# Row maximum as one float32r row of Q, placed by one DMA, in a kernel whose steps stand at places read from tables with four knots a layer

### What does this kernel compute?

```
def block(x, c):                      # layers 0, 2 and 3; 16 heads of 9 channels
    sh1, sc1, g1, sh2, sc2, g2 = split(silu(c) @ w_mod + b_mod, 6)
    q, k, v = heads((ln(x) * (1 + sc1) + sh1) @ w_qkv + b_qkv)   # layer 0 also normalises q and k
    p = softmax(q @ k.T / 3)          # 32 x 16 matrices of 128 x 128
    x = x + g1 * (merge(p @ v) @ w_proj + b_proj)
    h = ln(x) * (1 + sc2) + sh2
    return x + g2 * mlp(h)            # layer 3: the two best of 4 experts, by gates
def rotate(x, c):                     # layer 1
    U = qr(P)[0]; R = expm(skew(silu(c) @ W.T + b))
    return x + ((x @ U) @ R - x @ U) @ U.T
```

### What does the change do?

The reduce `mx` writes float32r itself, and `mq` is gone with its tile MQ and its semaphore. `mt` transposes MX, 16 columns in place of 32; `me` copies 16 partitions in place of 32; `md` is one DMA in place of two; `s2` contracts over 28 rows in place of 29, and KT has ones in one row. The tables have four numbers a layer, read by straight lines between them; the MLP's groups have a place each (START "mlp 0", "mlp 2", "mlp 3", eight numbers each). All numbers of the tables are new. One line of a table is shown:

```
-TILE = {"qkv": (-1.104, -0.853, -0.202, -1.18, -0.148, -0.788), "v": (-4.307, -1.466, 0.809, 6.198, 5.953, 3.338),
+TILE = {"qkv": ((-5.466, -1.008, -0.77, -1.631), (0.165, -0.711, -1.242, -0.624), (0.144, 1.05, 1.448, -8.014)),
...
     def lean(pos, l, part):
-        return pos[2 * l] + (pos[2 * l + 1] - pos[2 * l]) * part
+        x = part * (len(pos[l]) - 1)
+        k = min(int(x), len(pos[l]) - 2)
+        return pos[l][k] + (pos[l][k + 1] - pos[l][k]) * (x - k)
...
-        p = max(n_pos(l * B + G * g + 3) + START["mlp last" if g == NG - 1 else "mlp"][l], free)
-        free = p + START["mlp step"][l]
+        p = n_pos(l * B + G * g + 3) + START[f"mlp {LAY[l]}"][g]
...
-        MX = [sb(f"MX{i}", [128, NH]) for i in range(2)]
-        MQ = [sb(f"MQ{i}", [128, 2 * NH], F32R) for i in range(2)]
-        MS = [sb(f"MS{i}", [2 * NH, 128], F32R) for i in range(2)]
+        MX = [sb(f"MX{i}", [128, NH], F32R) for i in range(2)]
+        MS = [sb(f"MS{i}", [NH, 128], F32R) for i in range(2)]
...
                 elif stage == "md":
                     n = i[0]
                     w.wait_ge(*at("me", n))
-                    for part in range(2):
-                        e.dma_start(QT[n % NT][27 + part:128:32, :, :].bitcast(F32), MS[n % 2][NH * part:NH * part + NH, :].bitcast(
-                            F32)).then_inc(SEM[f"d_mr{n % 2}"], 16)
+                    e.dma_start(QT[n % NT][27:128:32, :, :].bitcast(F32), MS[n % 2][:, :].bitcast(F32)).then_inc(SEM[f"d_mr{n % 2}"], 16)
...
-                elif stage == "mq":
-                    n = i[0]
-                    f, q = MX[n % 2], MQ[n % 2]
-                    w.wait_ge(*at("mx", n))
-                    if n >= 2:
-                        w.wait_ge(*at("mt", n - 2))
-                    link(e.tensor_copy(q[:, 0:NH], f[:, :]))
-                    after()
-                    e.tensor_tensor(q[:, NH:2 * NH], f[:, :], q[:, 0:NH].bitcast(F32), ALU.subtract).then_inc(SEM["mq"], 1)
...
                 elif stage == "mt":
-                    w.wait_ge(*at("mq", n))
-                    e.transpose(bk[0:2 * NH, 0:128], MQ[n % 2][:, :].bitcast(F32), eye[:, :]).then_inc(SEM["mt"], 1)
+                    w.wait_ge(*at("mx", n))
+                    e.transpose(bk[0:NH, 0:128], MX[n % 2][:, :].bitcast(F32), eye[:, :]).then_inc(SEM["mt"], 1)
...
                 elif stage == "s2":
                     n = i[0]
                     bk = take(stage, i)
-                    w.wait_ge(f"d_mr{n % 2}", 32 * (n // 2 + 1))
+                    w.wait_ge(f"d_mr{n % 2}", 16 * (n // 2 + 1))
                     for h in range(NH):
                         j, r = divmod(h, 4)
-                        c, q = 512 * r + 128 * j, slice(32 * r, 32 * r + 29)
+                        c, q = 512 * r + 128 * j, slice(32 * r, 32 * r + 28)
```

More of the change, by code:

```diff
@@ L430 @@
-STEP = {"mxt": (1.28, 0.78, 0.736), "up": (0.342, 0.242, 0.093), "dn": (1.955, 2.35, 0.075), "expert": (-7.345, -18.869, 0.902)}
-START = {"layer 2": 4.15, "layer 3": 6.311, "mlp": (2.572, 1.587, 3.868), "mlp last": (-2.1, 2.954, 4.013),
-         "mlp step": (4.104, -0.409, -0.003), "rot": 3.148, "rot step": 0.695, "qr": -0.383, "qr step": 0.364, "e1": -8.21,
-         "e1 step": 1.443, "e2": 11.622, "e3": -2.368, "e5": 0.271, "e6": 2.35, "sq": 7.23, "sq step": 1.437, "q1": 1.092,
-         "q2": -3.295, "switch": 0.477, "lend": -0.24, "mod 0": 0.304, "mod 2": 2.02, "mod 3": 2.807, "gates": -9.168,
-         "piece": -0.651, "wq 0": -13.098, "wf 0": -0.205, "wf step": 0.714, "wq 2": 8.148, "wf 2": -1.922, "wq 3": 0.415,
-         "x": -10.312, "x step": 0.066, "qr early": 1.295}
+PAIR = {"ln": ((13.674, 4.188, 0.829, -3.487), (8.04, 5.722, 4.595, -1.265), (7.832, 4.504, -3.625, 24.496)),
[6 rows of a table added]
@@ L439, in order @@
+EXPERT = {"up": ((-2.548, 1.082, -1.488, -4.458), (-3.187, -1.857, -4.663, -9.309), (-2.058, 0.389, 1.32, 1.625)),
[4 rows of a table added]
+STEP = {"mxt": (1.195, 0.198, 0.512), "up": (0.022, 0.327, 0.138), "dn": (2.29, 2.271, 0.272),
+        "expert": (-7.345, -18.869, 0.899)}
+START = {"layer 2": 4.355, "layer 3": 6.716, "rot": 6.218, "rot step": 0.743, "qr": -0.443, "qr step": 0.366,
[7 rows of a table added]
 def order():
@@ L491, in order @@
             put(p + lean(pos, l, n % B / (B - 1)), name, n)
-    free = 0.0
     for m in range(NM):
         l, g = divmod(m, NG)
-        p = max(n_pos(l * B + G * g + 3) + START["mlp last" if g == NG - 1 else "mlp"][l], free)
-        free = p + START["mlp step"][l]
+        p = n_pos(l * B + G * g + 3) + START[f"mlp {LAY[l]}"][g]
         group, expert = ({k: lean(v, l, g / (NG - 1)) for k, v in d.items()} for d in (GROUP, EXPERT))
@@ L562, in order @@
         put(START["sq"] + START["sq step"] * S_SQ + 0.1 * n, "ef", n)
-    return {(stage, i): pos for pos, _, stage, i in sorted(at)}
+    return {(stage, i): round(pos, 4) for pos, _, stage, i in sorted(at)}
 class Waits:
@@ L943, in gpsimd_program @@
                 w.wait_ge("z_misc", NVA + k + 1)
-                e.memset(stack(k, 1)[:, :, 27:29].bitcast(F32), 1.0).then_inc(SEM["z_qk"], 1)
+                e.memset(stack(k, 1)[:, :, 27:28].bitcast(F32), 1.0).then_inc(SEM["z_qk"], 1)
             e.memset(XHA[:], 0.0).then_inc(SEM["z_pool"], 1)
@@ L1131, in scalar_program @@
                     if n >= 2:
-                        w.wait_ge(f"d_mr{n % 2}", 32 * (n // 2))
-                    e.copy(MS[n % 2][:, :], bank["mt", i][0:2 * NH, 0:128]).then_inc(SEM["me"], 1)
+                        w.wait_ge(f"d_mr{n % 2}", 16 * (n // 2))
+                    e.copy(MS[n % 2][:, :], bank["mt", i][0:NH, 0:128]).then_inc(SEM["me"], 1)
                 elif stage == "ex":
@@ L1430, in vector_program @@
                     if n >= 2:
[L1431 removed]
+                        w.wait_ge(*at("mt", n - 2))
                     e.tensor_reduce(MX[n % 2][:, :], bank["s1", i][:, :].rearrange("p (h k) -> p h k", h=NH), AX.X, ALU.max,
                                     negate=True).then_inc(SEM["mx"], 1)
[L1434 to L1442 removed]
                 elif stage == "on":
```

18 lines of the change are left out of this document (7 added, 11 removed), and 60 rows, old and new, of tables (EXPERT, PAIR, START, TILE).

### What did one profiled run look like?

One profiled execution on the slowest core, in us unless ns is written; L12 is line 12 of the kernel. 1 busy time (PEld: TensorE's weight loads), 2 busy tenths in 40 slices (PEclk: granted clock), 3 DMA queues, 4 the chain that ended last, 5 costly groups with the idle time before them and its releaser, 6 DMA issues.

```text
span 3964.2 us, 35778 instructions
## 1 busy us (share of the span) xinstructions
PE 3944.8 (100%) x13172; PEld 2720.7 (69%) x13172; DVE 937.7 (24%) x2757; ACT 932.6 (24%) x1786; POOL 620.4 (16%) x734
## 2 busy tenths in 40 slices
PE   9999999999999999999999999999999999999999
PEld 7367666666776557766666666776767777777777
DVE  2323223232322223322222232111212111211000
ACT  1222233223222122222222222122222222222010
POOL 2222223323221001011111112001010101010110
DMA  2110000000000011000000000000000000000000
GB/s 65 36 28 16 14 19 17 19 14 14 22 15 21 5 32 48 24 21 24 23 21 23 24 24 20 15 7 20 7 18 9 17 11 16 11 15 12 12 6 3
DMA packets 98066, 76.11 MB, mean 19 GB/s; under 512 B 25536, under 2 KB 83179, under 8 KB 97766
## 3 DMA queue, kind: packets, MB, share of 16 engines
q1 hardware_dynamic: 97894, 73.83, 6.6%
HBM read 43.27 MB, written 28.95 MB: 18 GB/s over the span
## 4 chain that ended last, share of the span: by engine, by line
PE 99%; ACT 0%; issue 0%; DVE 0%; DMA 0%; POOLq 0%; POOL 0%; SPq 0%; DVEq 0%
PE p_B L1681 24%; PE p_B L1815 22%; PE p_B L1687 8%; PE p_B L1770 7%; PE p_B L1934 4%; PE p_S L1747 4%; PE p_S L1761 4%; PE p_B L1693 3%; PE p_S L1681 2%; PE p_S L1693 2%; PE p_B L1779 2%; PE p_B L1780 2%; PE p_S L1770 1%; PE p_B L1858 1%; PE p_B L1720 1%; PE p_B L1721 1%
## 5 line engine op out<-in xcount | busy, mean ns | idle before, releaser
L1815 PE MATMUL p_B<-s_pC,s_H 128*128 128x144 f32 x1880 | 892.7, 745 | 0.0
L1815 PEld LDWEIGHTS p_B<-s_pC,s_H 128*128 128x128 f32 x1880 | 773.4, 454 | 101.7 <-issue 17.6
L1687 PE MATMUL p_B<-s_eye,s_QK 128*128 128x128 f32 x760 | 338.3, 659 | 0.1
L1432 DVE TENSOR_REDUCE s_MX<-p_S 128x16 f32<-128x2048 f32 x96 | 219.9, 2290 | 345.4 <-PE p_S L1747 345.4
L1192 ACT ACTIVATE s_H<-p_B,s_pC 128x512 f32<-128x512 f32 x198 | 136.0, 687 | 640.0 <-PE p_B L1681 640.0
L1770 PE MATMUL p_B<-s_Pm,s_VA 128*32 128x128 f32 x2624 | 276.5, 647 | 0.0
L1687 PEld LDWEIGHTS p_B<-s_eye,s_QK 128*128 128x128 f32 x760 | 174.9, 241 | 116.6 <-issue 64.7
L1141 ACT ACTIVATE s_Pm<-p_S 128x2048 f32<-128x2048 f32 x96 | 180.2, 1877 | 275.6 <-PE p_S L1761 275.3
L1681 PE MATMUL p_B<-s_XMh,s_WFh 128*128 128x512 f32 x198 | 230.2, 1162 | 0.8 <-ACT s_H L1192 0.8
L1770 PEld LDWEIGHTS p_B<-s_Pm,s_VA 128*32 128x32 f32 x2624 | 150.3, 185 | 103.4 <-issue 71.1
L1681 PE MATMUL p_B<-s_XMs,s_WFs 80*128 80x512 f32 x198 | 220.3, 1112 | 0.0
(11 more groups left out here) (330 smaller groups left out, 4963.6 us busy)
## 6 DMA issues: line engine op xcount, KB each, us to landing
heads<-s_OT SPq DMA_DIRECT2D x96, 256.0 KB, 2.0
s_GM<-gates SPq DMA_DIRECT2D x48, 144.0 KB, 3.2
s_GA<-gates SPq DMA_DIRECT2D x96, 72.0 KB, 2.9
s_OC<-heads SPq DMA_DIRECT2D x192, 36.0 KB
s_RB<-sums SPq DMA_DIRECT2D x192, 36.0 KB
s_QT<-s_MS SPq DMA_DIRECT2D x192, 8.0 KB
s_SG<-in_main SPq DMA_DIRECT2D x33, 72.0 KB, 2.0
out<-s_X SPq DMA_DIRECT2D x8, 288.0 KB, 3.6
```

Of the source, the lines that this page charges most:

```text
L1432: e.tensor_reduce(MX[n % 2][:, :], bank["s1", i][:, :].rearrange("p (h k) -> p h k", h=NH), AX.X, ALU.max, negate=True).then_inc(SEM["mx"], 1)
L1687: r = e.transpose(bk[:, 128 * j:128 * j + 128], QK[n % NQK][:, c:c + 128].bitcast(F32), eye[:, :])
L1815: ins = e.matmul(bk[:, 256 * i2:256 * i2 + C], hb[0:n, c, 128 * t:128 * t + 128], w2[l][0:n, 5 * x + c, :], start=(c == 0), stop=(c == 4))
```

### How fast was the old version?

| | |
|---|---|
| time, median of 3 runs | 1346.28 us (1345.57 to 1349.48) |
| span of the profiled execution | 3964.2 us (no time of its own is given beside the span) |
| PE busy in it | 3944.8 us |
| DVE busy | 937.7 us |
| ACT busy | 932.6 us |
| POOL busy | 620.4 us |
| granted TensorE clock | 1.000 in the mean |

### What happened to the run time?

Change in run time: -1.2%.

The changed kernel took 1327.82 us, median of 4 runs (1326.48 to 1331.69), beside 1345.92 us of the kernel before (4 runs, 1336.0 to 1349.48). The ratio is 0.9884, 95% interval 0.9838 to 0.9931: 1.2% faster. Repeated later it was 1327.6 us (6 runs) against 1344.5, 0.9881 (0.9839 to 0.9924). The forecast was 1322 us, and 6 us off is within its range; two of its terms were nevertheless wrong, in opposite directions.

A forecast was written before the change was run, and what follows sets the result against it. The prediction took VectorE, 85% busy, as the fullest visible engine in layers 0 to 2, and PE as what is left in layer 3. It summed 13 + 0 + 0 + 2.6 + 8.4 = 24 us off 1346.3: 1322 us, range 1296 to 1352.

The forecast's parts named there:

- mean factor of 0.340: Whole kernel: timed run over recorded span, 1346.28 / 3964.2, used to scale PE's durations and the stretches to a timed run.
- The split of the maximum: VectorE, each tile: cast and subtraction removed, 39.7 us in all; half of 26.5 us in layers 0 to 2 counted, 13 us.
- The chain at 0: From the reduce to `s2`: shorter by 0.414 us and one 0.556 us issue a tile, hidden by other work, counted 0.
- The text's own sign against it: Chain term is wrong if a kernel with old split and new places is 20 us or more slower than the new one.
- The second DMA at 0: SP's queue: 53 us of issues go, hidden behind other work, counted 0; 53 us over 96 tiles was the upper bound.
- Table loads: ScalarE: 72 loads in place of 82, 12.8 us; two in the first 64 tiles count 2.6 us, the other eight 0.
- Places and fillers: PE, layers 0 to 2: 56 fewer fillers, gaps used for work worth up to 16.7 us; half counted, 8.4 us.
- the places' term is wrong: Holds if old places without the split give all the gain, or new places with the split are slower than before.
- The text's sign for the sum: Whole kernel: the timed run falls by two to three times what ScalarE and fillers alone give (11 us).
- full relief: Rival: VectorE limits layers 0 to 2, so 26.5, 2.6 and 16.7 us all come off; 46 us, 1300 us; chance 0.25.
- the wait behind `s1`: Rival: PE waits for the reduce before `mt`, some 0.4 us a tile, 38 us in all; 1360 us; chance 0.13.
- PE is the limit: Rival: PE fills the timed run, freed VectorE and ScalarE time is hidden; gain 0 to 4 us, 1344 us; chance 0.12.

The follow-up runs named there:

- old list: The kernel before, with its order of all steps and banks held fixed; with the split 1345.92 us, with the split taken out 1326.22 us.
- new list: The changed kernel, with its order of all steps and banks held fixed; without the split 1327.82 us, with the split put back 1350.88 us.
- VectorE load: Changed kernel, order fixed, with the split's cast and subtraction run on VectorE behind each reduce; result unread, `mt` waits for the reduce alone: 1350.61 us.
- the two kernels with the split in the chain: Changed kernel, order fixed, split put back and `mt` waiting for it: with two DMAs and 29 rows 1350.88 us, with one DMA and 28 rows 1356.88 us.
- old list, no split: Kernel before, order and banks fixed, only the split taken out (float32r reduce, no MQ instructions, one DMA, 28 rows): 1326.22 us, ratio 0.9894.

### Why was the prediction right, and where not?

*What bounds the kernel.* "The recording stretches PE's instructions" was wrong. The mean factor of 0.340 then hid what matters: PE's transposes of Q and K fell from 659 to 287 ns, a factor of 0.44. PE is the fullest engine, 93%, also in the first 440 us (399.96 us against VectorE's 348.33). Nor do all stretches shrink alike: before reaches its 64th reduce at 811 us, not near 759, and VectorE is busy for 77% up to there and 57% behind, not 85% and 50%. The next span was 1326.4, not 3915; VectorE's busy time, 894 for 902, and the 112 records came as stated; ScalarE's, 886 for 920, carried the stretched execution's 932.6, and its fall of 12 was the predicted 13. The Trainium skill, "Perfetto Trace Analysis", section "Engine Utilization", expects at least one engine near full use: PE's 93% agrees, as far as busy time is a measure of use. What the rival drew from it, that a freed VectorE is then hidden, does not hold, as a full PE still idles 86 to 89 us and its pace follows these gaps.

*The split of the maximum* was forecast at 13 us and measured 15 in the old list, 23 in the new. The mechanism, VectorE's occupancy, is shown for the new list by "VectorE load", which costs 23 with no change to the chain; for the old list it is argued from that. Two things were mis-sized. In the new list the loss in layers 0 to 2 is some 20 of the 26.5 us, not half of them (in the old list, 11 us, the half is about right); and layer 3 is not 0 but 3 to 7. "VectorE is idle half of the time there" was a mean that says nothing on whether it is late when PE needs it. Missing in the working was the second price of a wait, the clock: by the mean clocks of the runs, about 1198 / 0.958 - 1198 / 0.966 = 10 of the 23 us, and, with 0.970 over the 33 runs of before in that comparison, 1211 / 0.970 - 1211 / 0.975 = 6 of the old list's 15.

*The chain at 0* held within what the runs tell: 0 to 6 us between "VectorE load" and the two kernels with the split in the chain. The text's own sign against it came true, as the new list with the split is 23 us slower than without, over the 20 named. But that sign can't tell the chain from VectorE's time, and "VectorE load" gives the 23 to the latter. *The second DMA at 0* is not contradicted: 4 and -6 in two pairs. *The reduce at 0* held: 2284 ns in the mean, 2286 before.

*Table loads* (2.6 us): 72 for 82, as the list said, 12 us less of ScalarE. In the traces both kernels make 27 loads up to the 64th reduce, so all ten fall behind it, where the text counted them at 0. Their worth wasn't tried apart from the places; it is inside the next term.

*Places and fillers* (8.4 us, with the loads 11) was the step that failed. Without the split, old and new lists are equal (1326 and 1328 us), and with it the new one is 10 slower. Of the text's two conditions for "the places' term is wrong" the second came true, and the first with the old order held fixed (planned anew from the old tables, it is 70 us slower). "Taking it out gains nothing by itself" was also wrong: 56 fewer fillers take 16 us off PE's work (means of the two profiles each, 1211.7 to 1195.6), and the clock takes most of it back, 0.975 in "old list, no split" against 0.966, which is 1195 / 0.966 - 1195 / 0.975 = 11 us. For a kernel that is planned anew the search was needed all the same: the old tables without the split give 1396 us.

So the time came out right by luck: one term was too small by 2 to 10 us and another too large by about 11. The text's sign for the sum, a fall of two to three times 11 us, was missed: 18 us, or 16 by the ratio. *The rivals:* full relief (1300) and the wait behind `s1` (1360) did not come; `mt` waits for the reduce for 1.1 us in all, so the cover of the list is enough. That PE is the limit was half true, as told above.

What stays open: how the 23 us in the new list and the 15 in the old divide between VectorE being late for the maximum and for other steps. It would take the load at other places of VectorE's list, which wasn't tried. A rival for the difference between 23 and 15 is also untested: the new places were made for the kernel without the split and the old ones for the kernel with it, so part of the 23 may be a list that no longer fits, as every small edit of it costs something.

### What carries over to other kernels?

When a profile's span and the timed run don't fit, profile the same kernel again before reasoning from either. Read an idle engine's price in short windows with the granted clock beside them, and set the same spot of the kernel without the edit next to it before laying a wait to the edit: a wait of the matrix engine costs its length and then the slow stretch behind it, and a filler is PE time bought for clock, and more is not always better (in one list: 0 fillers +36 us, 225 the best of three counts, 328 +9). To judge an edit that comes with a new order, hold the order fixed, old and new, with and without the edit: four kernels told here that the edit carries the whole gain, with the old order as with the new.

### What did the runs show of the hardware that was not expected?

- One profiled execution ran PE's instructions two to three times as long as another of the same program (3964.2 us and 1341.9 us) with no entry of the granted clock in its record (the 1.000 of its page), while VectorE and ScalarE kept their pace (937.7 and 926.6; 932.6 and 897.9 us busy). Sixteen of the 64x128 products took 3.3 to 3.4 us there, 1.09 at full clock and 1.97 at half clock elsewhere. A clock below the half level all through is a rival that the record can't exclude; what it was can't be told. It did not come back in 13 further profiles.
- The granted clock has two levels within a stretch, 1.00 and 0.50, and its share differs between executions of one program: before ran from 0.959 (1351.0 us) to 0.978 (1335.1 us), about 0.9 us for each 0.001 of mean clock over its 80 runs on record.
- A power on GpSimd is dear, 5.46 us for 128x32 and 0.76 for 128x2, where an addition of 128x4 took 0.23 on the same engine.
